# A block of counts turned into floats by ScalarE and VectorE together instead of by ScalarE alone

## The chip, the cores and the metric

The kernel runs on one core of a Trainium2 chip. The metric is the time of one execution on the device in microseconds (us). A profiled execution also has a span, from its first instruction to its last.

## The reference

A graph network of four stages over 3125 nodes of 32 features and 50,000 edges (src, dst). Each stage takes a layer-normalised, rectified copy `h` of the running `x` and adds its output to `x`:

```python
x = x + L0(h)   # degree-normalised sum: segment_sum(h[src] * norm, dst)
x = x + L1(h)   # 4 iterations: x' = relu(alpha1 * segment_sum(x'[src], dst) + bias)
x = x + L2(h)   # 3 gated layers: sigmoid/tanh of weighted segment sums times weight matrices
x = x + L3(h)   # spline convolution: 3 convolutions with trilinear basis weights per edge
```

All stages share the edges, so the sums of L0 and L1 are products with one 3125 x 3125 matrix: entry (s, d) counts the edges from s to d. L2 takes the same with the sums of the edge weights for entries.

## The kernel before, in words

The kernel first sorts the edges into groups, sums degrees, makes the first spline convolution, and then builds two dense matrices in DRAM, block by block: `adj`, 25 blocks of 125 x 3125 counts held as uint16, and `adjw`, the same with float32 weights. After that come five dense rounds (one for L0, four for L1), three layers (L2), and the rest of the spline stage.

A **dense round** multiplies the node features with all 25 blocks. For block number i (0 to 124 over the five rounds), SyncE loads the counts from DRAM into one of four buffers (`cring`, lines 435 to 439); ScalarE casts them into one of two float32 buffers (`ring`, `count_floats`, lines 995 to 1000) and signals `a_float`; TensorE waits for it and makes seven products of 448 or 437 columns (lines 749 to 762), and signals `a_used`. A cast waits until the product of the block two before it is done, a load until the cast of the block four before it is. A round ends when TensorE signals `dense_done`; then VectorE and ScalarE copy the sums out, TensorE transposes them, VectorE makes the next features, clears the sums and signals `agg_copied`, on which the next round begins.

**Messages** of the second spline convolution are laced into these rounds and into the layers: 228 pairs of edge groups, numbered b. `upto` and `LACE` (lines 82 and 83) say which b stand behind which block: in the dense rounds 23 for every 25 blocks, and none behind a round's first block. A message goes over all engines:

- GpSimd gathers two sets of 128 rows by indirect DMA (line 564) into one of six buffers (`XS`), and scatters the two results of the message five before it (`LAG`, lines 549 to 571). For this loop it waits on `x_turned` (a row buffer is free) and `x_msg` (a result is there).
- TensorE transposes the rows (`turn_rows(b + 1)`, line 728) and, behind that, makes two products (`knot_products(b)`, line 740).
- ScalarE picks the weights (`cell_weights`, line 981) and copies the transposed rows out of PSUM (line 993).
- VectorE multiplies the products with the basis (line 1391) and adds up (line 1397) in `messages(b)`, and signals `x_msg`.

Each engine's program is written out in one order. On ScalarE the cast of block j + 1 stands in front of what the messages behind block j need (`copies_back`, lines 1002 to 1016); on VectorE `laced` (line 1401) holds only the messages. Semaphores alone order the engines against one another.

Of the kernel before, what the change touches and what calls it, by code (L numbers as in the profile page):

```python
# [25 lines left out]
def gnn_kernel(nc, x, src, dst, edge_attr, edge_weight, node_vec, alpha1, alpha2, alpha3, alpha4,  # L26
               conv_w, conv_b, wc, bg, stn1_w, stn1_b, stn2_w, stn2_b, stn3_w, stn3_b, stn4_w,
               stn4_b, sconv_w, sconv_b, out):
    N = x.shape[0]
# [4 lines left out]
    NJ = N // NP  # L34
# [40 lines left out]
    RING = 4  # L75
# [3 lines left out]
    assert SIDE % 2 == 0 and GTURNS * 2 >= NJ * SIDE  # L79

    COUNTS = ROUNDS * NJ
    upto = [min(min(i, COUNTS) * 23 // 25 + max(i - COUNTS, 0) * 38 // 25, NPAIR) for i in range((ROUNDS + LAYERS) * NJ + 1)]
    LACE = [range(a, b) for a, b in zip(upto, upto[1:])]
    assert upto[-1] == NPAIR and E < 2 ** 16
# [6 lines left out]
    with ctx:  # L91
# [3 lines left out]
        def sem(name):  # L95
            return ctx.enter_context(nc.semaphore(name))
# [134 lines left out]
        ring = [arena[0:NP, U * 8 * H + n * N:U * 8 * H + (n + 1) * N] for n in range(2)] + \  # L231
            [hT[0:NP, 0:N], wide[0:NP, 0:N]]

        cring = [b[0:NP, n * (N + 1) // 2:(n + 1) * (N + 1) // 2].bitcast(U16)[:, 0:N] for b in (hT, wide) for n in range(2)]
# [54 lines left out]
        a_loaded = [sem(f"a_loaded{n}") for n in range(RING)]  # L289
        a_used = sem("a_used")  # L290
        c_loaded = [sem(f"c_loaded{n}") for n in range(RING)]
        a_float = sem("a_float")
        t_used = sem("t_used")
        t_landed = [sem(f"t_landed{n}") for n in range(TG)]
        dense_done = sem("dense_done")
# [71 lines left out]
        def _(sp):  # L367
# [66 lines left out]
            sp.wait_ge(edges_ready, 2)  # L434
            for i in range(COUNTS):
                if i >= RING:
                    sp.wait_ge(a_float, i - RING + 1)
                for p0, p1 in ((0, 112), (112, NP)):
                    sp.dma_start(cring[i % RING][p0:p1], adj[i % NJ, p0:p1]).then_inc(c_loaded[i % RING], 16)
            for m in range(LAYERS * NJ):  # L440

                if m < 2:
                    sp.wait_ge(a_float, COUNTS - m % 2)
                else:
                    sp.wait_ge(a_used, COUNTS + m - RING + 1)
                for p0, p1 in ((0, 112), (112, NP)):
                    sp.dma_start(wring[m % RING][p0:p1], adjw[m % NJ, p0:p1]).then_inc(a_loaded[m % RING], 16)
# [155 lines left out]
        def _(pe):  # L603
# [118 lines left out]
            def turn_rows(b):  # L722

                pe.wait_ge(x_landed[b % XS], 32 * (b // XS) + 32)
                if b >= 2:
                    pe.wait_ge(x_copied, b - 1)
                c = (2 + b % 2) * BANK
                pe.transpose(PS[:, c:c + P], xrow[:, b % XS].rearrange("p u f -> p (u f)"),
                             ident[:, :]).then_inc(x_turned, 1)

            def knot_products(b):

                pe.wait_ge(x_copied, b + 1)
                pe.wait_ge(w_copied, b + 1)
                if b >= 2:
                    pe.wait_ge(x_read, b - 1)
                for u in range(2):
                    c = (GSUM0 + 2 * (b % 2) + u) * BANK
                    half = slice(u * H, (u + 1) * H)
                    pe.matmul(PS[:, c:c + 8 * H], xT[half, b % 2, :], wcell[half, b % 2, :], start=True,  # L740
                              stop=True).then_inc(x_mm, 1)

            def blocks(k):

                pe.wait_ge(agg_copied, 4 + k)
                if k == 0:
                    pe.wait_ge(loaded_z, 32)
                    turn_rows(0)
                for j in range(NJ):
                    i = k * NJ + j  # L750
                    if i < COUNTS:
                        from_ = ring[i % 2]
                        pe.wait_ge(a_float, i + 1)
                    else:
                        w_ = i - COUNTS
                        from_ = wring[w_ % RING]
                        pe.wait_ge(a_loaded[w_ % RING], 32 * (w_ // RING) + 32)
                    for m, c, w in DPARTS:
                        o = PS[D * (m % 4):D * (m % 4) + D, (m // 4) * BANK:(m // 4) * BANK + w]
                        mm = pe.matmul(o, cur[:, j, :], from_[:, c:c + w], start=False, stop=True,  # L760
                                       skip_group_check=True)
                    mm.then_inc(a_used, 1)
                    for b in LACE[i]:
                        if b + 1 < NPAIR:
                            turn_rows(b + 1)
                        knot_products(b)

                pe.matmul(PS[0:1, 2 * BANK - 1:2 * BANK], zeros_l[:, 0:1], iota16[:, 0:1], start=True,
                          stop=True).then_inc(dense_done, 1)

            def layer_round(l):

                blocks(ROUNDS + l)
                n_mm[0] += 1
                pe.wait_ge(mm_ready, n_mm[0])
                pe.wait_ge(sum_copied, 2 * (ROUNDS + l + 1))

                done = LACE[(ROUNDS + l + 1) * NJ - 1].stop
                pe.wait_ge(x_read, done)
                pe.wait_ge(x_copied, min(done + 1, NPAIR))  # L780
                for j in range(NJ):
                    c = BANK * (j // 5) + 3 * D * (j % 5)
                    mm = pe.matmul(PS[0:NP, c:c + 3 * D], acc[0:D, j:N:NJ], gate_w[:, l].rearrange("i g o -> i (g o)"),
                                   start=True, stop=True)
                mm.then_inc(mm_done, 1)

            def dense_round(k):

                blocks(k)
                pe.wait_ge(sum_copied, 2 * (k + 1))  # L790
                for j in range(NJ):
                    c = D * j
                    mm = pe.transpose(PS[0:NP, c:c + D], acc[0:D, j:N:NJ], ident[0:D, 0:D])
                mm.then_inc(fold_done, 1)
# [135 lines left out]
        def _(act):  # L930
# [64 lines left out]
            def count_floats(i):  # L995

                act.wait_ge(c_loaded[i % RING], 32 * (i // RING) + 32)
                if i >= 2:
                    act.wait_ge(a_used, i - 1)
                nc.scalar.copy(ring[i % 2], cring[i % RING]).then_inc(a_float, 1)  # L1000

            def copies_back(k):

                if k == 0:
                    act.wait_ge(edges_ready, 2)
                    count_floats(0)

                    act.wait_ge(loaded_z, 32)
                    act.wait_ge(agg_copied, 4)
                    rows_back(0)  # L1010
                for j in range(NJ):
                    if k * NJ + j + 1 < COUNTS:
                        count_floats(k * NJ + j + 1)
                    for b in LACE[k * NJ + j]:
                        if b + 1 < NPAIR:
                            rows_back(b + 1)
# [6 lines left out]
            for stage in STAGES:  # L1023
# [15 lines left out]
                elif stage[0] == "dense":  # L1039
                    k = stage[1]  # L1040
# [9 lines left out]
                elif stage[0] == "layer":  # L1050
                    k = stage[1]
# [19 lines left out]
        def _(dve):  # L1071
            V = nc.vector
# [313 lines left out]
            def messages(b):  # L1386

                h = b % 2
                c = (GSUM0 + 2 * h) * BANK
                dve.wait_ge(x_mm, 2 * b + 2)  # L1390
                V.tensor_tensor(xprod[:, h], PS[:, c:c + 2 * BANK].rearrange("p (u c f) -> p u c f", u=2, f=H),  # L1391
                                basis2[:, 2 * b:2 * b + 2, :].unsqueeze(3).broadcast_to([P, 2, 8, H]),
                                ALU.mult).then_inc(x_read, 1)
                dve.wait_ge(x_read, b + 1)
                if b >= XS:
                    dve.wait_ge(x_sent[b % XS], 32 * (b // XS))
                V.tensor_reduce(xmsg[:, b % XS], xprod[:, h].rearrange("p u c f -> p u f c"), AX.X,  # L1397
                                ALU.add).then_inc(x_msg, 1)
                dve.wait_ge(x_msg, b + 1)

            def laced(k):

                for j in range(NJ):
                    for b in LACE[k * NJ + j]:
                        messages(b)

            def dense_round(k):

                link(V.memset(PS[:, 0:2 * BANK], 0.0))
                signal(agg_copied)  # L1410
                laced(k)
                dve.wait_ge(dense_done, k + 1)
                for m, c, w in DPARTS[:4]:
                    cp = V.tensor_copy(acc[0:D, c:c + w], PS[D * m:D * m + D, 0:w])
                cp.then_inc(sum_copied, 1)
                dve.wait_ge(fold_done, k + 1)
                for a in (0, BANK // D):
                    n = min(BANK // D, NJ - a)
                    CP(agg[:, a:a + n, :], PS[0:NP, D * a:D * (a + n)].rearrange("p (j d) -> p j d", d=D))
# [356 lines left out]
```

## Time and profile before

| | |
|---|---|
| median of 3 runs | 5058.62 us (5058.59 to 5062.62) |
| profiled execution, its own time | 5059.9 us |
| its span | 5058.2 us |
| TensorE products busy | 3233.5 us (64%) |
| VectorE busy | 3096.2 us (61%) |
| GpSimd busy | 2699.8 us (53%) |
| ScalarE busy | 1103.8 us (22%) |

In the rows, PE is TensorE, PEld its weight load, DVE VectorE, ACT ScalarE, POOL GpSimd, SP SyncE. L1000 is line 1000 of the kernel. Times in a timeline are counted from the start of the span, and what stands in brackets is the idle time of the engine just before the instruction and what ended it. "issue" there is time in which the engine waited for nothing that the profile shows. A row that ends in x14 merges fourteen instructions. Waiting and issuing are not counted as busy, so a busy share is not the share of the time in which an engine is free.

### The profile page before, as it was taken

The numbers are of one execution on the slowest core, as the hardware profiler recorded it, in microseconds if no ns is written. First come the engines' busy times: TensorE is split into PE (matmuls) and PEld (weight loads), VectorE is DVE, ScalarE is ACT, GpSimd is POOL, SyncE is SP. The second block draws the span as 40 slices with busy tenths as digits, with TensorE's granted clock in tenths as the row PEclk, the third lists the DMA queues.
The fourth block names the chain that finished last, engine by engine and source line by source line (L and its number), as shares of the span: only waits on it lengthen the run. The fifth ranks groups of instructions, "written<-read, shape, count | busy, mean of one in ns | idle before, by whom it ended". The sixth has DMA issues, their size and how long they took to land. (4 is left out here: it accounts for less than half of the span.)

```text
span 5058.2 us, 68306 instructions
## 1 busy us (share of the span) xinstructions
PE 3233.5 (64%) x15973; PEld 2113.0 (42%) x15974; DVE 3096.2 (61%) x5279; ACT 1103.8 (22%) x1869; POOL 2699.8 (53%) x2557
## 2 busy tenths in 40 slices
PE   2443392567888888666665656658759999923333
PEld 2222392556656666322221121228636666623332
DVE  7999876656666666666666656663323333366666
ACT  0000000001111111488886333320012222200000
POOL 1588878777400000267777767540067772067776
PEclk9555555769999999889998777765555555555555
DMA  3000003002222122567778979752126666523333
GB/s 153 2 4 4 3 3 50 2 2 65 70 63 63 59 63 63 127 172 184 185 185 203 234 177 217 188 122 61 36 68 193 195 195 191 185 76 91 90 92 85
DMA packets 205982, 533.62 MB, mean 105 GB/s; under 512 B 99068, under 2 KB 115327, under 8 KB 181765
## 3 DMA queue, kind: packets, MB, share of 16 engines
q1 hardware_dynamic: 116248, 428.53, 30.3%
q0 software_dynamic: 87696, 89.40, 8.6%
q10 hardware_dynamic: 1872, 13.63, 0.6%
q8 instruction: 85, 1.39, 0.1%
q14 instruction: 81, 0.66, 0.1%
HBM read 309.02 MB, written 222.31 MB: 105 GB/s over the span
## 5 line engine op out<-in xcount | busy, mean ns | idle before, releaser
L564 POOL DMA_INDIRECT arena<-tab_h,cdst x456 | 443.0, 971 | 896.4 <-issue 890.7
L703 PE MATMUL PS<-arena 128*125 x4032 | 655.4, 307 | 66.6 <-issue 29.8
L593 POOL DMA_INDIRECT arena<-tab_z,row x416 | 458.5, 1102 | 362.6 <-DVEq L1083 230.3
L577 POOL DMA_INDIRECT basis<-tab_t,row x416 | 401.8, 966 | 447.8 <-DMA tab_t<-t 321.4
L531 POOL DMA_INDIRECT rows_dram<-acc,early x392 | 503.2, 1284 | 194.0 <-issue 121.7
L703 PEld LDWEIGHTS PS<-arena 128*125 x4032 | 512.6, 137 | 199.9 <-issue 193.6
L553 POOL DMA_INDIRECT msgs<-arena,crow x456 | 451.6, 990 | 236.6 <-issue 132.7
L1391 DVE TENSOR_TENSOR arena<-PS,basis 128x1024 f32<-128x1024 f32 x228 | 279.2, 1225 | 389.5 <-PE PS L740 387.8
L540 POOL DMA_INDIRECT rows_cell<-wide,early x392 | 420.7, 1073 | 123.7 <-issue 123.4
L851 PE MATMUL PS<-wb 128*125 128x32 f32 x832 | 195.8, 398 | 404.4 <-DVEq L1569 404.4
L1397 DVE TENSOR_REDUCE arena<-arena 128x128 f32<-128x1024 f32 x228 | 443.4, 1945 | 7.9
L760 PE MATMUL PS<-arena,cur 125*32 125x448 f32 (+1 forms) x2268 | 315.5, 616 | 186.0 <-ACT arena L1000 142.8
L1368 DVE TENSOR_SCALAR arena<-iota,dstg 128x626 f16 x504 | 197.0, 391 | 320.8 <-issue 162.1
L892 PE MATMUL PS<-wb,hcur 32*125 32x512 f32 x500 | 378.1, 906 | 14.9 <-DVE hcur L1607 9.1
L1373 DVE TENSOR_SCALAR arena<-iota_k,pay,basis 128x126 f16 x1512 | 385.7, 319 | 0.0
L851 PEld LDWEIGHTS PS<-wb 128*125 128x125 f32 x832 | 182.5, 326 | 418.4 <-issue 418.4
L981 ACT COPY iota<-wb 64x256 f32 x912 | 322.9, 400 | 130.5 <-PE PS L740 126.7
L740 PE MATMUL PS<-iota,arena 64*128 64x512 f32 x912 | 294.4, 726 | 0.0
L1599 DVE TENSOR_TENSOR pay<-basis,PS 128x12 f32<-128x12 f32 x104 | 17.5, 168 | 411.4 <-PE PS L872 358.1
L1030 ACT CAST acc<-PS 125x626 uint16<-125x626 f32 x125 | 85.1, 681 | 790.4 <-PE PS L708 790.4
L760 PEld LDWEIGHTS PS<-arena,cur 125*32 125x32 f32 x2268 | 72.0, 118 | 431.6 <-ACT arena L1000 235.2
L654 PE MATMUL PS<-arena 128*125 128x75 f32 x784 | 179.6, 425 | 106.1 <-DVE arena L1329 105.8
(261 smaller groups left out, 5335.3 us busy)
## 6 DMA issues: line engine op xcount, KB each, us to landing
tab_z<-arena SPq DMA_DIRECT2D x100, 1120.0 KB
arena<-adjw SPq DMA_DIRECT2D x37, 1367.2 KB
hT<-adj SPq DMA_DIRECT2D x63, 683.6 KB
wide<-adj SPq DMA_DIRECT2D x62, 683.6 KB
adjw<-acc SPq DMA_DIRECT2D x125, 273.4 KB
wide<-adjw SPq DMA_DIRECT2D x19, 1367.2 KB
hT<-adjw SPq DMA_DIRECT2D x19, 1367.2 KB
adj<-acc SPq DMA_DIRECT2D x125, 136.7 KB
```

The costliest lines, as they stand in the source:

```text
L531: nc.gpsimd.indirect_dma_start(out=rows_dram, out_offset=bass.IndirectOffsetOnAxis(ap=pos_i[:, t:t + 1], axis=0), in_=pay0[:, t, :], in_of ...
L540: nc.gpsimd.indirect_dma_start(out=rows_cell, out_offset=bass.IndirectOffsetOnAxis(ap=pos2_i[:, t:t + 1], axis=0), in_=pay20[:, t, :], in_ ...
L553: nc.gpsimd.indirect_dma_start(out=msgs, out_offset=bass.IndirectOffsetOnAxis(ap=crow[:, 2 * b + u:2 * b + u + 1], axis=0), in_=xmsg[:, b ...
L564: nc.gpsimd.indirect_dma_start(out=xrow[:, b % XS, u, :], out_offset=None, in_=tab_h, in_offset=bass.IndirectOffsetOnAxis(ap=cdst[:, 2 * b ...
L577: nc.gpsimd.indirect_dma_start(out=trow[:, g, :], out_offset=None, in_=tab_t, in_offset=bass.IndirectOffsetOnAxis(ap=row2[:, g:g + 1], axi ...
L593: nc.gpsimd.indirect_dma_start(out=raw[:, b * B + u, 0:2 * SIDES * D], out_offset=None, in_=tab_z, in_offset=bass.IndirectOffsetOnAxis(ap= ...
L703: mm = pe.matmul(PS[0:NP, at:at + HW], asrc[:, bass.ds(slot * (4 * LW) + l * LW, NP)], ahot[:, bass.ds(slot * (2 * HW) + n * HW, HW)], sta ...
L760: mm = pe.matmul(o, cur[:, j, :], from_[:, c:c + w], start=False, stop=True, skip_group_check=True)
L851: mm = pe.matmul(PS[0:NP, bass.ds(group[b * B + u] * D, D)], grq[:, b, u, :], gmsg[:, b, u, 0:D], start=False, stop=False, skip_group_chec ...
L892: mm = pe.matmul(PS[0:NP, c:c + (k1 - k0) * D], hcur[0:D, :], wz[0:D, plane * KS * KS + k0:plane * KS * KS + k1, :], start=True, stop=True)
L1373: one = V.tensor_scalar(asrc[:, bass.ds(slot * (4 * LW) + (l + 1) * LW, LW)], iota_k[:], pay[:, bass.ds(g, 1), 0], wsplit[:, l, bass.ds(g, ...
L1397: V.tensor_reduce(xmsg[:, b % XS], xprod[:, h].rearrange("p u c f -> p u f c"), AX.X, ALU.add).then_inc(x_msg, 1)
```

## The change

`SHARE` is three fifths of the 3125 columns, 1875. ScalarE casts columns 0 to 1874 of a block, VectorE columns 1875 to 3124 (1250 of them), and VectorE signals `a_float_v` for its part. TensorE's product, and SyncE's loads into `cring` and into the buffers of the layers, wait for both signals. On VectorE, the cast of block j + 1 stands in front of the messages behind block j, as on ScalarE, and the cast of the very first block stands in front of the first round.

```diff
+    SHARE = N * 3 // 5
...
-        a_float = sem("a_float")
+        a_float, a_float_v = sem("a_float"), sem("a_float_v")
...
                 if i >= RING:
                     sp.wait_ge(a_float, i - RING + 1)
+                    sp.wait_ge(a_float_v, i - RING + 1)
...
                 if m < 2:
                     sp.wait_ge(a_float, COUNTS - m % 2)
+                    sp.wait_ge(a_float_v, COUNTS - m % 2)
...
                         pe.wait_ge(a_float, i + 1)
+                        pe.wait_ge(a_float_v, i + 1)
...
-                nc.scalar.copy(ring[i % 2], cring[i % RING]).then_inc(a_float, 1)
+                nc.scalar.copy(ring[i % 2][:, 0:SHARE], cring[i % RING][:, 0:SHARE]).then_inc(a_float, 1)
...
+            def count_floats(i):
+
+                dve.wait_ge(c_loaded[i % RING], 32 * (i // RING) + 32)
+                if i >= 2:
+                    dve.wait_ge(a_used, i - 1)
+                V.tensor_copy(ring[i % 2][:, SHARE:N], cring[i % RING][:, SHARE:N]).then_inc(a_float_v, 1)
+
             def laced(k):
 
+                if k == 0:
+                    count_floats(0)
                 for j in range(NJ):
+                    if k * NJ + j + 1 < COUNTS:
+                        count_floats(k * NJ + j + 1)
                     for b in LACE[k * NJ + j]:
                         messages(b)
```

## Rows read from the trace of the kernel before

**Rows 1.** Windows: length, busy us (count) of PE, PEld, DVE, ACT, POOL; clock; DMA.

```profile
2105.00:2717.00 612.00, 403.73 (x2431) 128.39 (x2431) 399.91 (x278) 540.42 (x720) 442.74 (x452) 0.91 0.73 184
2717.00:3367.00 650.00, 390.93 (x1742) 124.63 (x1742) 400.51 (x284) 202.19 (x582) 446.15 (x456) 0.74 0.85 203
```

**Rows 2.** Waits from 2105 to 2717 us: us in total, times, longest.

```profile
PE PS L760 <- ACT arena L1000: 142.8, 102, 2.7
...
POOL msgs L553 <- DVE arena L1397: 36.0, 14, 13.2
```

**Rows 3.** Timeline, ScalarE in the second dense round: start us, us, instruction [idle before].

```profile
2314.91 2.80 ACT L1000 CAST arena<-wide 125x3125 f32<-125x3125 uint16 x1
...
2319.35 2.80 ACT L1000 CAST arena<-hT 125x3125 f32<-125x3125 uint16 x1
```

**Rows 4.** Timeline, GpSimd there: first gathers of two successive messages.

```profile
2316.74 0.97 POOL L564 DMA_INDIRECT arena<-tab_h,cdst  x1 [0.30 <-issue]
...
2321.87 0.97 POOL L564 DMA_INDIRECT arena<-tab_h,cdst  x1 [0.30 <-issue]
```

**Rows 5.** Timeline, end of the second dense round to the first message of the fourth.

```profile
2348.18 0.33 PE L728 MATMUL PS<-ident,arena 128*128 128x128 f32 x1 [2.07 <-DMA arena<-tab_h,cdst]
...
2366.43 4.87 PE L760 MATMUL PS<-arena,cur 125*32 125x448 f32 x28 [4.84 <-DVEq L1083]
...
2376.18 1.00 POOL L553 DMA_INDIRECT msgs<-arena,crow  x1 [5.72 <-DVE arena L1397]
...
2488.94 5.05 PE L760 MATMUL PS<-arena,cur 125*32 125x448 f32 x28 [4.84 <-DVEq L1083]
...
2498.87 1.00 POOL L553 DMA_INDIRECT msgs<-arena,crow  x1 [4.62 <-DVE arena L1397]
```

**Rows 6.** Groups by shape, 2105 to 2717 us: busy us, mean ns, idle before.

```profile
L1397 DVE TENSOR_REDUCE arena<-arena 128x128 f32<-128x1024 f32 x114 | 226.3, 1985 | 3.9
...
L564 POOL DMA_INDIRECT arena<-tab_h,cdst x230 | 223.5, 972 | 70.1 <-issue 66.5 <-PE PS L728 3.7
...
L553 POOL DMA_INDIRECT msgs<-arena,crow x222 | 219.9, 990 | 99.5 <-issue 63.5 <-DVE arena L1397 36.0
...
L981 ACT COPY iota<-wb 64x256 f32 x464 | 163.9, 400 | 1.4
...
L1391 DVE TENSOR_TENSOR arena<-PS,basis 128x1024 f32<-128x1024 f32 x115 | 140.8, 1225 | 183.8 <-PE PS L740 183.4
```

**Rows 7.** Timeline, GpSimd and VectorE before the spline stage.

```profile
801.56 0.96 POOL L540 DMA_INDIRECT rows_cell<-wide,early  x1 [0.30 <-issue]
...
807.83 0.38 DVE L1088 CAST basis<-basis 128x416 f32<-128x416 bf16 x1
...
810.61 0.81 DVE L1087 TENSOR_SCALAR arena<-pay 128x1248 f32<-128x1248 f32 x1
810.67 1.71 POOL L540 DMA_INDIRECT rows_cell<-wide,early  x1 [0.30 <-issue]
811.46 0.81 DVE L1087 TENSOR_SCALAR arena<-arena 128x1248 f32<-128x1248 f32 x1
...
815.29 1.46 DVE L1085 TENSOR_TENSOR arena<-arena 128x1248 f32<-128x1248 f32 x1
```

**Rows 8.** Timeline, GpSimd and VectorE at two round boundaries.

```profile
2238.23 1.22 POOL L564 DMA_INDIRECT arena<-tab_h,cdst  x1 [0.30 <-issue]
...
2238.75 0.58 DVE L1087 TENSOR_SCALAR h<-h 125x800 f32<-125x800 f32 x1
...
2737.33 0.97 POOL L553 DMA_INDIRECT msgs<-arena,crow  x1 [0.30 <-issue]
...
2738.09 0.59 DVE L1087 TENSOR_SCALAR h<-h 125x800 f32<-125x800 f32 x1
...
2739.74 0.58 DVE L1088 COPY cur<-hs 125x800 f32<-125x800 f32 x1
2739.89 1.26 POOL L564 DMA_INDIRECT arena<-tab_h,cdst  x1 [0.31 <-issue]
```

## The prediction

> **What bounds the kernel now.** I read the windows first, then the waits of the stretch that the change touches, then the order of time on ScalarE, on GpSimd (POOL) and at a round's end.
>
> The counts are turned into floats only in the five dense rounds, which fill the stretch from 2105 to 2717 us [rows 1]: 612 us, in which ScalarE is busy for 540.4, GpSimd for 442.7, TensorE for 403.7 and VectorE (DVE) for 399.9. ScalarE looks like the bound, and the waits seem to say so: TensorE's dense products stood 142.8 us waiting for the cast of L1000 [rows 2]. In order of time the same: two casts begin at 2314.91 and 2319.35, one turn of 4.44 us, of which the cast is 2.80 [rows 3].
>
> The second row of [rows 2] spoils that reading. GpSimd waited for VectorE's messages only 36.0 us in the whole stretch. Its busy share hides this, since the pause of 0.30 us that it makes in front of each of its indirect DMAs is not counted as busy. One message is two gathers and two scatters: the gather pair that begins at 2316.74 is followed by the next at 2321.87 [rows 4], so GpSimd needs 5.13 us a message. A round has 25 blocks and 23 messages, and 23 x 5.13 = 118.0 us. The first products of two successive rounds begin at 2366.43 and 2488.94 [rows 5], 122.5 us apart. What is left, 4.5 us, is the stall in which GpSimd has run through its lead (six row buffers, scatters five messages behind) and waits for the round's first message: 5.72 us at 2376.18 and 4.62 at 2498.87 [rows 5]. At the end of the round before, TensorE was waiting for a gather and not for a cast: L728 at 2348.18 had stood 2.07 us for the DMA [rows 5]. So the rows are made by two loops that are nearly equal. ScalarE's turn is shorter than GpSimd's and catches up within a round; then GpSimd sets the pace, and over the boundary it only pays back a lead.
>
> **ScalarE's part.** From 256 columns at 400 ns [rows 6] and 3125 at 2797 (2.80 in [rows 3]) a column costs 0.836 ns and an instruction 0.186 us. 1875 columns make 1.75 us: 1.05 us less a block, 125 times, 131 us of ScalarE's time. Its turn falls from 4.44 to 3.4 us. I count this as nothing, since the round is held by GpSimd's 118.0 us plus the stall. The stall doesn't shrink: it ends with the first message of the round, for which TensorE has to make two dense products (4.87 us in the row at 2366.43 [rows 5]) from blocks cast before the round began.
>
> **VectorE's part.** It gains 125 casts of 1250 columns, uint16 to float32, SBUF to SBUF. A cast from a 2-byte to a 4-byte type took 0.38 us for 416 columns [rows 7], two columns a cycle; a tensor_scalar of 1248 columns took 0.81 and a product of two tensors, one column a cycle, 1.46 [rows 7]. I take 0.81, the row that the cast row points to, and keep 1.46 as the upper end. A message costs VectorE 1.225 + 1.985 = 3.21 us [rows 6]; with the cast 4.02 us a block, under GpSimd's 5.13. Behind each cast the block's message is queued on VectorE, and for it GpSimd's scatter and TensorE's next product wait; in GpSimd's pace VectorE has 1.1 us of slack, so this is hidden. The cast's own wait, for the dense product two blocks back, has ended before VectorE is through with the message in front of it. At a round's start VectorE casts the second block while TensorE is at the first of the two dense products (4.87 us for both); that hides 0.81 and would hide 1.46. TensorE and SyncE get one wait more a block, each for a cast that ends no later than the old one in its turn; a count load still has the time of three blocks, 3 x 4.44 = 13 us. None of this adds to the path.
>
> **What the cast does to GpSimd.** Here is the price. An undisturbed indirect DMA takes 0.96 to 0.97 us on GpSimd [rows 7, 8]. At 810.67 one took 1.71: a tensor_scalar of 0.81 us had begun 0.06 earlier and a second began at 811.46; the DMA ended at 812.38, 0.11 behind the second [rows 7]. At the round boundaries, with no other long operation across them: the gather at 2238.23 took 1.22, ending 0.12 behind a tensor_scalar that ran from 2238.75 to 2239.33; the one at 2739.89 took 1.26, ending 0.83 behind a copy that was running when it began (2739.74 to 2740.32); the scatter at 2737.33, with a tensor_scalar beginning 0.76 into it, took its 0.97 [rows 8]. VectorE's operations kept their 0.58 to 0.81. So GpSimd needs something that a two-column operation holds at two points of each DMA, at its start (0.83 then remain) and some 0.8 us in (0.12 remain).
>
> From these offsets I estimate the delay for a cast of 0.81 that begins at a time f after a DMA's start, DMAs being 1.27 apart. For f from 0.04 to about 0.75 it covers the late point, and the DMA ends at f + 0.81 + 0.12 instead of 0.97: a delay of f - 0.04, 0.36 in the middle. For f from 0.75 to 1.27 it is running when the next DMA begins, which ends at f + 0.81 + 0.83 instead of 2.24: f - 0.60, 0.41 in the middle. Over all f: (0.71 x 0.36 + 0.52 x 0.41) / 1.27 = 0.37 us a cast. The ends are 0 (a cast that just fits between two points) and 0.71. Less than nothing is excluded, since no part of GpSimd's own work goes.
>
> Of a round's 25 casts some three meet GpSimd in its lead, in front of the stall, where a delay only eats the stall. So 22 x 5 = 110 casts count: 110 x 0.37 = 41 us. GpSimd's loop becomes 5.13 + 0.37 x 22/23 = 5.48 us a message, still the longest; what is late next is again the gather. Nothing behind the dense rounds takes this back: the layers wait for the last round's result, and all the rest for the layers. The profiled execution took 5059.9 us (span 5058.2), 1.3 over the median of 5058.62. 5059.9 + 41 = 5101.
>
> The Trainium skill, "SBUF — State Buffer", section "Who interferes with whom", says that VectorE and GpSimd share a port pair, and that whichever instruction issues first keeps it for its whole length while the other fully blocks. By that a cast beginning inside a DMA would wait, not the DMA. [Rows 8] show the DMA at 2238.23 lengthened by an operation that began 0.52 us into it, which speaks against the rule in this form; its result is the first rival.
>
> **The rivals.** *VectorE gives way:* the cast waits for GpSimd's DMA to end. VectorE's turn is then at most 3.21 + 0.81 + 0.97 = 4.99 us, still under 5.13, and GpSimd is untouched: 5060, not slower, within 4 us. It decides by which of the two is lengthened when a cast falls inside a DMA. For it: the scatter at 2737.33 lost nothing. Against it: [rows 7, 8] otherwise. That is the case the skill's rule describes.
>
> *The cast runs at one column a cycle:* 1.46 us and no contention. VectorE's turn is 3.21 + 1.46 + two gaps of 0.03 = 4.73, 0.29 over the 4.44 that ScalarE set; 23 x 0.29 = 6.7 a round, less about 1 that TensorE already waited for gathers at the ends: 6 x 5 = 30, 5090. Against it: the 0.38 us row.
>
> *ScalarE is the bound after all:* the turn falls from 4.44 to VectorE's 4.05, 0.39 x 23 x 5 = 45 us faster, 5015. For it: the 142.8 us. Against it: GpSimd's 118.0 of 122.5 us a round. It would need the stalls to vanish, and all of them in the stretch are 36.0 us [rows 2].
>
> **How the numbers follow.** The forecast has 0.70 (5101; its own bounds, 0.08 to 0.71 us a cast, give 5069 to 5138). VectorE gives way 0.14, one column a cycle 0.10, ScalarE the bound 0.06. A measurement of this kernel can tell about 0.2%, 10 us, from no change. Faster is the last rival, 0.06; the same is the first, 0.14; slower is the forecast and the second, 0.80. The range from 5068 to 5138 leaves out those 0.20.
>
> **What would show it.** L1000 at 1.75 us and VectorE casts at 0.81. L564 and L553 in the dense stretch, 443.4 us together [rows 6], at about 484, with durations of 1.1 to 1.7 us among them, and each long one with a cast across its start or its late part. The distance between rounds, 122.5, at about 130.6. TensorE's 142.8 us for L1000 mostly gone and its waits at L728 for gathers grown in their place. The stretch of the layers still 650 us [rows 1]. The prediction is wrong if L564 and L553 keep 0.97 and 0.99 us, if the casts are longer than 0.81, or if rounds get shorter than 122 us.

## The result, and the profile after

The changed kernel takes 5099.56 us (median of 4 runs, 5099.1 to 5101.05), the kernel before 5060.62 beside it: a ratio of 1.0083 [1.0069, 1.0096]. It is slower, and 1.4 us from the forecast of 5101. The profiled execution took 5099.1 us (span 5097.4).

The windows, as in [rows 1], cut at the end of the last dense round:

```profile
2105.00:2757.00 652.00, 435.93 (x2430) 140.81 (x2430) 493.88 (x403) 411.97 (x719) 477.12 (x459) 0.85 0.70 178
2757.00:3407.00 650.00, 390.25 (x1745) 125.85 (x1743) 397.76 (x282) 202.45 (x582) 438.01 (x449) 0.73 0.84 199
```

The dense stretch grew from 612 to 652 us and the layers' stretch still has 650. ScalarE lost 128 us of work in the first and VectorE gained 94, yet the number to look at is GpSimd's, whose program was not touched: 477.1 us for 442.7 (459 instructions instead of 452 fall into the longer window). The waits of that stretch, as in [rows 2]:

```profile
PE PS L731 <- DMA arena<-tab_h,cdst: 102.5, 38, 26.1
...
PE PS L764 <- DVE arena L1410: 68.5, 63, 2.6
...
POOL msgs L556 <- DVE arena L1401: 38.3, 10, 11.5
...
PE PS L764 <- ACT arena L1004: 10.6, 10, 1.3
```

TensorE's 142.8 us for ScalarE's cast have become 10.6. In their place it waits 68.5 us for VectorE's cast (L1410) and 102.5 for gathered rows (L731, which was L728). Groups by shape, as in [rows 6]:

```profile
L567 POOL DMA_INDIRECT arena<-tab_h,cdst x235 | 241.6, 1028 | 71.6 <-issue 65.8 <-PE PS L731 5.8
L556 POOL DMA_INDIRECT msgs<-arena,crow x224 | 236.0, 1053 | 103.6 <-issue 65.3 <-DVE arena L1401 38.3
L1401 DVE TENSOR_REDUCE arena<-arena 128x128 f32<-128x1024 f32 x114 | 219.3, 1924 | 3.9
...
L1004 ACT CAST arena<-wide 125x1875 f32<-125x1875 uint16 x62 | 108.8, 1754 | 28.7 <-PE PS L764 27.4
...
L1410 DVE CAST arena<-hT 125x1250 f32<-125x1250 uint16 x63 | 54.8, 871 | 12.6 <-DMA hT<-adj 5.8 <-PE PS L764 4.5 <-DVE PS L1424 0.4
L1410 DVE CAST arena<-wide 125x1250 f32<-125x1250 uint16 x62 | 53.7, 868 | 12.6 <-PE PS L764 9.9 <-DVE PS L1424 0.8
```

ScalarE's cast takes the 1.75 us forecast, and VectorE's own message work is no longer than it was (L1401: 1924 ns, 1985 before). The mean gather went from 972 to 1028 ns and the mean scatter from 990 to 1053. Which ones were lengthened is seen in the timeline of GpSimd and VectorE in the second dense round, around the times of [rows 4]:

```profile
2309.50 1.00 POOL L556 DMA_INDIRECT msgs<-arena,crow  x1 [0.30 <-issue]
2310.11 1.00 DVE L1410 CAST arena<-hT 125x1250 f32<-125x1250 uint16 x1
2310.80 1.15 POOL L556 DMA_INDIRECT msgs<-arena,crow  x1 [0.31 <-issue]
...
2316.10 1.36 POOL L556 DMA_INDIRECT msgs<-arena,crow  x1 [0.30 <-issue]
...
2316.53 0.81 DVE L1410 CAST arena<-hT 125x1250 f32<-125x1250 uint16 x1
```

The cast at 2316.53 begins 0.43 into a scatter; the scatter ends 0.12 behind the cast and takes 1.36 for 0.97. The cast at 2310.11 begins 0.61 into one: that scatter keeps its time, the cast itself takes 1.00 instead of 0.81, and the next scatter ends 0.84 behind it and takes 1.15.

GpSimd's time can be added up. From its first scatter in round 0 to its first in layer 0 it runs 460 indirect DMAs, makes a pause of 0.30 us in front of each, and stalls for the first message of rounds 1 to 4 and of layer 0. The table sets this against the distance from the first product of round 0 to the first product of layer 0. The column "rest" is what is left of that distance: the pauses, 138.7 to 138.8 us in every kernel, and 0.8 to 2.2 us at the two ends, since a first scatter doesn't follow the first product at the same distance everywhere. In us, for the kernels below (the last three columns are the whole distance, the last round alone, and the ratio to the kernel before):

| kernel | 460 DMAs | stalls, rounds 1-4 | stall, layer 0 | rest | distance | last round | ratio |
|---|---|---|---|---|---|---|---|
| before | 453.4 | 27.8 | 10.7 | 139.6 | 631.5 | 105.1 | |
| changed | 478.9 | 31.5 | 18.9 | 140.9 | 670.2 | 117.2 | 1.0083 [1.0069, 1.0096] |
| relief alone | 452.2 | 28.5 | 19.7 | 139.8 | 640.2 | 112.9 | 1.0007 [0.9994, 1.0020] |
| both cast | 487.0 | 29.6 | 20.8 | 139.6 | 676.9 | 119.5 | 1.0086 [1.0056, 1.0116] |
| one column a cycle | 451.0 | 39.1 | 20.6 | 140.0 | 650.8 | 113.4 | 1.0036 [1.0023, 1.0048] |
| split, small loads | 478.1 | 21.2 | 22.4 | 140.2 | 661.9 | 119.8 | 1.0055 [1.0038, 1.0071] |
| one caster, small loads | 452.2 | 23.9 | 20.7 | 140.0 | 636.8 | 113.7 | 0.9999 [0.9987, 1.0011] |
| split, weights held | 476.8 | 37.9 | 10.5 | 140.4 | 665.6 | 109.6 | 1.0071 [1.0047, 1.0095] |
| relief alone, weights held | 454.2 | 27.6 | 12.2 | 140.3 | 634.3 | 106.5 | 1.0007 [0.9997, 1.0018] |

Of the 38.7 us between the first two rows, 25.5 are longer DMAs, 11.9 longer stalls (8.3 of them in front of layer 0), and 1.3 lie at the ends; the pauses are the same.

### The profile page after: what moved, and what is told of

It reads as the page before. It is cut to its first block and busy times, and to the rows that moved or that the text cites. A ratio compares the mean times of both kernels' runs of the same rounds, so it can differ in the third digit from the quotient of the medians.

```text
span 5097.4 us, 68689 instructions
## 1 busy us (share of the span) xinstructions
PE 3266.5 (64%) x15973; PEld 2130.7 (42%) x15974; DVE 3191.0 (63%) x5404; ACT 975.9 (19%) x1869; POOL 2722.5 (53%) x2557
## 5 line engine op out<-in xcount | busy, mean ns | idle before, releaser
L567 POOL DMA_INDIRECT arena<-tab_h,cdst x456 | 456.3, 1001 | 897.5 <-issue 889.6
L556 POOL DMA_INDIRECT msgs<-arena,crow x456 | 464.3, 1018 | 251.0 <-issue 132.7
L1401 DVE TENSOR_REDUCE arena<-arena 128x128 f32<-128x1024 f32 x228 | 436.4, 1914 | 7.8
L764 PE MATMUL PS<-arena,cur 125*32 125x448 f32 (+1 forms) x2268 | 326.5, 634 | 122.6 <-DVE arena L1410 68.5
L743 PE MATMUL PS<-iota,arena 64*128 64x512 f32 x912 | 311.0, 764 | 0.0
L731 PE MATMUL PS<-ident,arena 128*128 128x128 f32 x228 | 84.0, 368 | 296.0 <-DMA arena<-tab_h,cdst 295.6
L731 PEld LDWEIGHTS PS<-ident,arena 128*128 128x128 f32 x228 | 34.4, 151 | 498.8 <-DMA arena<-tab_h,cdst 398.5
```

What stands on the lines that cost most here:

```text
L556: nc.gpsimd.indirect_dma_start(out=msgs, out_offset=bass.IndirectOffsetOnAxis(ap=crow[:, 2 * b + u:2 * b + u + 1], axis=0), in_=xmsg[:, b ...
L567: nc.gpsimd.indirect_dma_start(out=xrow[:, b % XS, u, :], out_offset=None, in_=tab_h, in_offset=bass.IndirectOffsetOnAxis(ap=cdst[:, 2 * b ...
```

## The experiments

Each starts from the kernel before or from the changed one and keeps the other lines. An expectation has missed where none of its ranges holds what was measured.

**Relief alone.** ScalarE casts three fifths, nobody the rest: those columns are zeroed once and stay so.

```diff
-nc.scalar.copy(ring[i % 2], cring[i % RING]).then_inc(a_float, 1)
+nc.scalar.copy(ring[i % 2][:, 0:N * 3 // 5], cring[i % RING][:, 0:N * 3 // 5]).then_inc(a_float, 1)
```

> ScalarE casts its 1875 columns as after the change, VectorE casts nothing: the last 1250 columns of each block are left out, so the time tells only what ScalarE's relief is worth by itself. Theory (GpSimd's message loop sets the pace of the dense rounds): no gain, 5055 to 5070 us, indirect DMAs at their 0.97 and 0.99 us, TensorE's waits for the cast mostly gone and its waits for gathers grown in their place. Rival (ScalarE's cast is the bound): about 105 us off 125 blocks at most, 5015 us or less. Second rival (what cost time after the change is that faster casts bunch the count loads, so that gathers land later): 5070 to 5100, near the changed kernel, with the DMAs unlengthened.

Ratio 1.0007 [0.9994, 1.0020], no gain. The median of 5072.56 us, with 5064.03 for the kernel before beside it, lies just inside the range of the second rival, and that rival is right in one place, the last round. The waits of the kernel before that [rows 2] leaves out, then the window of this run and its waits:

```profile
PE PS L728 <- DMA arena<-tab_h,cdst: 35.5, 12, 26.3
```

```profile
2105.00:2730.00 625.00, 437.37 (x2431) 135.13 (x2431) 394.53 (x280) 411.99 (x720) 452.00 (x461) 0.84 0.75 187
```

```profile
PE PS L728 <- DMA arena<-tab_h,cdst: 145.8, 66, 25.7
...
POOL msgs L553 <- DVE arena L1397: 35.2, 10, 13.8
...
PE PS L760 <- ACT arena L1000: 5.0, 11, 0.7
```

The wait that named ScalarE is gone and most of the time stands at the gathers: 142.8 + 35.5 us before, 5.0 + 145.8 now. The products took up what is missing: TensorE was busy for 437.4 us instead of 403.7, at a mean granted clock of 0.84 instead of 0.91. Rounds 0 to 3 kept their length all the same, so the lower clock of the changed kernel (0.85, with 435.9 us of products) isn't its price either. The last round grew from 105.1 to 112.9, which nothing in my prediction explained.

**Both cast.** ScalarE casts all 3125 columns as before, and VectorE casts 1250 more into a buffer that nobody reads; then the same with 2500.

```diff
-V.tensor_copy(ring[i % 2][:, SHARE:N], cring[i % RING][:, SHARE:N]).then_inc(a_float_v, 1)
+dve.wait_ge(a_float_v, i)
+V.tensor_copy(early[0:NP, 0:1250], cring[i % RING][:, N - 1250:N]).then_inc(a_float_v, 1)
```

> ScalarE casts all 3125 columns as before, VectorE casts the same 1250 columns as well, into a buffer that nobody reads: the cost on VectorE and GpSimd without the relief. Theory: the indirect DMAs in the dense rounds grow by some 26 us in all as after the change, and the time is 5080 to 5100 us; the relief was worth nothing. Rival (the relief hid a part of the cost): 5120 us or more. Rival (the cast costs nothing on GpSimd and the loss came with the shorter casts): 5060.

> As the one with both casts, but VectorE casts 2500 columns in vain, about 1.46 us instead of 0.81. Theory: the delay for GpSimd grows with the cast's length: by the two points in each DMA a cast of 1.46 us always covers at least one of them, some 0.5 to 0.7 us a cast on GpSimd and the rest on VectorE, 5120 to 5160 us. Rival (VectorE gives way, no contention): VectorE's turn 4.7 us against GpSimd's 5.13, 5060 to 5090.

With 1250 columns 1.0086 [1.0056, 1.0116], the changed kernel's ratio, though ScalarE had no relief: the price is VectorE's cast. The median of 5109.73 us lies between the ranges of the theory and of the first rival, so that expectation missed. With 2500 columns 1.0222 [1.0198, 1.0245], a median of 5179.16 us, above the 5120 to 5160 expected. Its timeline shows why:

```profile
2300.95 1.00 POOL L556 DMA_INDIRECT msgs<-arena,crow  x1 [0.30 <-issue]
...
2301.68 1.52 DVE L1411 CAST early<-wide 125x2500 f32<-125x2500 uint16 x1
2302.25 1.80 POOL L556 DMA_INDIRECT msgs<-arena,crow  x1 [0.31 <-issue]
...
2333.05 1.76 POOL L556 DMA_INDIRECT msgs<-arena,crow  x1 [0.30 <-issue]
2333.23 1.46 DVE L1411 CAST early<-hT 125x2500 f32<-125x2500 uint16 x1
```

The first cast begins 0.73 into a scatter, which keeps its time, and the next takes 1.80 us for 0.97. The second begins 0.18 into one, and that scatter ends 0.12 behind it and takes 1.76. 57 of the 125 casts begin 0.6 to 0.8 into a DMA; there the short cast cost GpSimd about 0.2 us, and the long one costs some 0.8. By the ratios the long cast costs 112 us over 125 casts, 0.90 each, and the short one 44, 0.35 each; by the 460 DMAs alone, 553.7 and 487.0 us, it is 0.80 and 0.27.

**One column a cycle.** The change with another operation on VectorE: a reduction over one element, 600 columns in 0.78 us; ScalarE takes 2525 in 2.30.

```diff
-SHARE = N * 3 // 5
+SHARE = N - 600
-V.tensor_copy(ring[i % 2][:, SHARE:N], cring[i % RING][:, SHARE:N]).then_inc(a_float_v, 1)
+V.tensor_reduce(ring[i % 2][:, SHARE:N], cring[i % RING][:, SHARE:N].unsqueeze(2), AX.X, ALU.add).then_inc(a_float_v, 1)
```

> VectorE casts 600 columns with a tensor_reduce over an axis of length 1, one column a cycle: about 0.80 us, as long as the cast of 1250 columns that ran two columns a cycle; ScalarE casts the other 2525 columns, about 2.30 us. VectorE is held as long as after the change and the messages stand behind the cast in the same order. Theory (the loss is contention of the two-column cast with GpSimd's indirect DMAs): the DMAs keep 0.97 and 0.99 us and the time is 5055 to 5070. Rival (the loss is the wait of the messages behind the cast in VectorE's order): near the changed kernel, 5090 to 5105, with the DMAs unlengthened.

Ratio 1.0036 [1.0023, 1.0048]. It takes VectorE as long as the split's 0.81, in the same place of the order. Its groups from 2105 to 2742 us:

```profile
L567 POOL DMA_INDIRECT arena<-tab_h,cdst x235 | 228.4, 972 | 71.6 <-issue 70.1 <-PE PS L731 1.5
L556 POOL DMA_INDIRECT msgs<-arena,crow x228 | 225.4, 989 | 112.2 <-issue 66.5 <-DVE arena L1401 45.7
...
L1410 DVE TENSOR_REDUCE arena<-hT 125x600 f32<-125x600 uint16 x63 | 49.0, 779 | 13.0 <-DMA hT<-adj 6.1 <-PE PS L764 4.6 <-DVE PS L1424 0.4
```

972 and 989 ns: the DMAs are back at [rows 6]. So it is not VectorE's time or order that lengthens them but the two-column operation. That VectorE converts fewer columns this way doesn't explain it: L1397, a reduction that reads 1024 columns in 1.99 us for every message, runs beside the 0.97 and 0.99 of [rows 6]. The Trainium skill, "SBUF — State Buffer", section "Who interferes with whom", says that a reduction never contends with GpSimd on this chip; these rows agree. But the kernel, with a median of 5083.77 us, lands between my two expectations: the stalls rose by 21 us, 10 of them in front of layer 0. Something else had changed.

**Small loads.** A count load behind the first few moves 256 of its 3125 columns (the rest of the block holds older counts); once with the split, once with ScalarE alone.

```diff
-sp.dma_start(cring[i % RING][p0:p1], adj[i % NJ, p0:p1]).then_inc(c_loaded[i % RING], 16)
+w = N if i < RING else 256
+sp.dma_start(cring[i % RING][p0:p1, 0:w], adj[i % NJ, p0:p1, 0:w]).then_inc(c_loaded[i % RING], 16)
```

> The changed kernel, but from the fifth block on only 256 of the 3125 columns of a block of counts are loaded (the casts then convert old data in the other columns): the loads are taken away from the gathers' path, all else stays. Theory (two costs: some 26 us of lengthened indirect DMAs, and some 12 us in which the last gathers of the rounds land late behind count loads and the layers' weight loads): the DMAs stay as long as after the change, rounds 0 to 3 get some 1 to 4 us shorter each, the last one keeps its extra 8 us, which come from the weight loads; 5085 to 5097 us. Rival (late landing has nothing to do with the loads): as the changed kernel, 5097 to 5103.

> The kernel before with the same cut of the count loads. ScalarE's turn of 4.44 us stays and GpSimd's 5.13 us a message too. Theory: 5050 to 5062 us, at most 2 us a round from gathers that land sooner. Rival (count loads hold up the gathers in the kernel before already): 5045 or less.

5088.63 us with the split and 5058.91 without, where the kernels with whole loads take 5099.56 and 5060.62 (the ratios in the table are each to a kernel before that ran beside). In the table the two differ by 25.0 us of distance, by 25.9 in the DMAs, and by under a microsecond in all else together. Freed from the count loads, the split costs up to layer 0 what its lengthened DMAs cost. The groups of the split, then of the one caster, 2105 to 2742 us:

```profile
L557 POOL DMA_INDIRECT msgs<-arena,crow x223 | 238.5, 1069 | 92.6 <-issue 66.5 <-DVE arena L1402 26.1
L568 POOL DMA_INDIRECT arena<-tab_h,cdst x233 | 236.0, 1013 | 71.0 <-issue 63.4 <-PE PS L732 7.6
```

```profile
L565 POOL DMA_INDIRECT arena<-tab_h,cdst x240 | 234.0, 975 | 73.2 <-issue 69.8 <-PE PS L729 3.3
...
L554 POOL DMA_INDIRECT msgs<-arena,crow x230 | 227.7, 990 | 98.0 <-issue 66.2 <-DVE arena L1398 31.8
```

The stalls go with the time from the end of the issue of a round's last gather to TensorE's turn of it. Over rounds 0 to 3 that is 12.6 us in all before, 16.5 in the changed kernel, 20.2 with one column a cycle, and 7.1 and 7.6 with small loads; the stalls that follow are 27.8, 31.5, 39.1, 21.2 and 23.9. So the count loads hold up gathers. The cast's place in VectorE's order is not what makes these stalls: with small loads they are no longer with the split than without it.

**Weights held.** In the changed kernel the last round ends so (TensorE, GpSimd and SyncE's queue, in order of time):

```profile
2743.86 0.76 SPq L450 DMA_DIRECT2D wide<-adjw  x2
...
2744.71 1.05 SPq L450 DMA_DIRECT2D hT<-adjw  x2
...
2745.81 1.74 SPq L450 DMA_DIRECT2D arena<-adjw  x4
...
2746.21 0.96 POOL L567 DMA_INDIRECT arena<-tab_h,cdst  x1 [0.30 <-issue]
...
2755.36 0.48 PE L731 MATMUL PS<-ident,arena 128*128 128x128 f32 x1 [8.95 <-DMA arena<-tab_h,cdst]
```

The issue of the round's last gather ended at 2747.17 (2746.21 + 0.96) and TensorE turned it at 2755.36, 8.2 us later, after a wait of 8.95; in the four rounds before, this took 3.1 to 5.1. Before that gather SyncE had issued two weight loads for the layers (125x3125 floats each, in two DMAs), set free by the last casts, and beside it two more. In the kernel before the same place reads:

```profile
2712.45 0.96 POOL L564 DMA_INDIRECT arena<-tab_h,cdst  x1 [0.30 <-issue]
...
2713.35 0.76 SPq L447 DMA_DIRECT2D wide<-adjw  x2
...
2715.01 0.33 PE L728 MATMUL PS<-ident,arena 128*128 128x128 f32 x1
```

The loads began when the last gather was all but out (2712.45 + 0.96), and TensorE turned it 1.6 later without a wait. This order hangs on less than a microsecond, and ScalarE's relief is not needed to upset it: with ScalarE alone and small loads the first weight load is issued 0.6 before the last gather's issue ends, that gather is turned 8.6 behind it, and the last round has 113.7 us; with both casts, where GpSimd comes later, it has 119.5. In the experiment the first of these loads waits until TensorE has turned the last message of the rounds; once with the change whole, once with the relief alone.

```diff
 sp.wait_ge(a_float, COUNTS - m % 2)
+sp.wait_ge(x_turned, upto[COUNTS] + 1)
```

> The changed kernel, whole, with one wait more: SyncE issues the layers' first weight load only when TensorE has turned the last gathered message that the rounds use (116 of them), where the changed kernel issues it as soon as the count blocks' last casts are done. Theory (of the 38 us that the change costs, about 25 are GpSimd's lengthened indirect DMAs and about 8 lie in the last round, where these loads stand in front of the last gathers): the last round falls from 117 to about 109-110 us from its first product to its end, the stall of GpSimd's scatters at the start of the layers from 19 to about 11 us, and the kernel from 5099.6 to 5089-5094. Rival (the last round is long because GpSimd's lateness has added up by then, whatever SyncE loads): 5097-5102, the last round still 115 us or more. Second rival (the layers pay for the held load: the first product of layer 0 waits for its weights): over 5102.

> The kernel before with ScalarE casting the first three fifths alone (the other columns are zeroed once and stay so) and the layers' first weight load held until the last message of the rounds is turned. Theory (ScalarE's relief by itself is worth nothing, and the 8 us that the last round lost in the run with the relief alone were the early weight loads): rounds 0 to 3 as in that run, the last round near 105 us instead of 112.9, and the kernel 5058-5068, the kernel before at 5061-5064. Rival (the relief is worth 8 us or more that the weight loads have hidden): 5045-5055. Rival (the last round is long for another reason): 5068-5075.

In the last round it did what was expected. With the split:

```profile
2750.93 0.33 PE L732 MATMUL PS<-ident,arena 128*128 128x128 f32 x1 [0.52 <-DMA arena<-tab_h,cdst]
...
2751.32 0.76 SPq L451 DMA_DIRECT2D wide<-adjw  x2
```

0.52 us of wait for 8.95, a last round of 109.6 us for 117.2, and 10.5 us of stall in front of layer 0 for 18.9. With the relief alone the last round went from 112.9 to 106.5. The time followed only in part. The split came to 5097.05 (5084.08 to 5099.54), not to 5089 to 5094: the time that the first rival gave, with a last round that speaks against it. In its profiled execution the stalls of rounds 1 to 4, which this wait does not touch, were 37.9 us instead of 31.5, so that the distance fell by 4.6 and not by 8; and behind the first product of layer 0 it took 5.9 us more than the changed kernel's. Up to the last round the two programs are the same, so such a difference can come from one execution to the next, but with one profile of each this is not shown; nor is it shown that the held loads cost nothing in the layers. The relief alone came to 1.0007 as without the wait: that relief is worth nothing holds also when this cost is gone.

**Twelve buffers.** XS from 6 to 12 and LAG from 5 to 11 (the added buffers lie in memory that is dead by then), so that GpSimd may run twelve messages ahead; with ScalarE alone, with the split, and with the one-column split.

```diff
-    XS = 6
-    LAG = 5
+    XS = 12
+    LAG = 11
```

> The kernel before with twelve row and twelve result buffers instead of six and scatters eleven messages behind instead of five, in memory that is free in this stretch; every engine's work is the same. GpSimd can run 56 us ahead instead of 26. Theory (GpSimd's loop with its stalls at the boundaries holds the dense rounds and the layers): the three stalls at the layers' boundaries, 10.65, 25.3 and 29.9 us, all but go, the dense rounds come down to ScalarE's 105.1 + 16.8 us, 0.6 less each; 4990 to 5015 us. Rival (VectorE, TensorE or ScalarE hold the rounds and the layers): 5055 to 5065.

> The changed kernel with the same twelve buffers. Theory: GpSimd's loop, 118 us a round and some 5 us of lengthened DMAs, is now without a stall and runs at about the 122 us that ScalarE alone allows, so the split costs less here, 0 to 25 us over the same buffers without it: 4995 to 5035 us. Rival (with the stalls gone ScalarE is the bound, and its relief now pays): faster than the twelve buffers without the split, by up to 20 us.

> Twelve message buffers, and the split with VectorE taking the last 600 columns by an operation that goes at one column a cycle (0.78 us), ScalarE the first 2525 (2.3 us). Theory (the end is set by GpSimd's queue through rounds and layers together: with twelve buffers the two-column split paid 21 us of longer indirect DMAs and got 20 us of stalls back, so both came to 5014; without the lengthening the same relief is kept): indirect DMAs of the rounds at 0.98-0.99 us each instead of 1.03, a kernel of 4985-5003. Rival (with twelve buffers the layers' weight loads set the end, and what the rounds save is waited for there): 5008-5020, as with twelve buffers and either cast. Second rival (ScalarE at 2.3 us a cast still sets the rounds): rounds near 100 us and 5003-5015.

5015.05 us (0.9910 [0.9893, 0.9927]), 5013.96 (0.9914 [0.9897, 0.9931]) and 4992.21 (0.9871 [0.9851, 0.9891]). The first stands at the upper edge of what was expected. The third beats both kernels of this case. The waits of the dense stretch, in that order:

```profile
PE PS L765 <- ACT arena L1005: 148.9, 103, 2.7
...
PE PS L733 <- DMA arena<-tab_h,cdst: 26.7, 1, 26.7
...
POOL msgs L558 <- DVE row L1402: 13.3, 4, 4.5
```

```profile
PE PS L769 <- DVE arena L1415: 96.5, 91, 2.3
...
PE PS L736 <- DMA arena<-tab_h,cdst: 42.7, 8, 25.6
...
PE PS L769 <- ACT arena L1009: 11.4, 11, 1.0
```

```profile
PE PS L769 <- DVE arena L1415: 103.0, 103, 2.2
...
PE PS L736 <- DMA arena<-tab_h,cdst: 39.2, 6, 26.0
```

With ScalarE alone the gathers no longer hold TensorE inside a round (one wait, at the stage's start), every round takes 104.9 to 105.1 us, and ScalarE's cast is what ends its waits: now the 148.9 us mean what they say. With the split the first three rounds take 97.0, 97.7 and 98.6 us: the relief is real there; the last two take 109.7 and 109.9. The windows over rounds and layers show why its time is still the same (one kernel each, same order):

```profile
2105.00:2711.00 606.00, 401.83 (x2431) 128.12 (x2431) 399.75 (x278) 539.89 (x720) 453.40 (x462) 0.92 0.74 186
2711.00:3327.00 616.00, 382.69 (x1742) 123.58 (x1742) 403.91 (x287) 202.47 (x582) 442.47 (x446) 0.76 0.89 214
```

```profile
2105.00:2700.00 595.00, 406.96 (x2431) 137.77 (x2431) 490.35 (x403) 411.78 (x721) 459.02 (x447) 0.90 0.78 193
2700.00:3328.00 628.00, 383.82 (x1742) 122.88 (x1742) 403.21 (x287) 202.16 (x581) 455.89 (x462) 0.75 0.87 206
```

```profile
2105.00:2682.00 577.00, 400.13 (x2431) 136.54 (x2431) 483.00 (x403) 478.54 (x720) 440.36 (x449) 0.91 0.79 200
2682.00:3308.00 626.00, 388.25 (x1743) 124.47 (x1744) 404.46 (x288) 202.28 (x582) 456.46 (x463) 0.73 0.87 207
```

GpSimd is busy 895.9 us in 1222 with ScalarE alone, 914.9 in 1223 with the split, 896.8 in 1203 with the one-column split. Its stalls over rounds and layers are 50, 28 and 28 us. The two-column split buys 22 us of shorter stalls with 19 us of longer DMAs, and GpSimd, which has to go through rounds and layers in one queue, is as late as before at the end. With the reduction its DMAs have 0.99 us again in the rounds (1.03 with the cast), and the relief stays.

## Why the prediction came out right

The sign and the cause were right; the size came out by two errors against each other.

- **ScalarE's relief at nothing**: right, 1.0007 twice. At six buffers GpSimd holds the rounds, as forecast. The rival "ScalarE is the bound after all" needs the deeper buffers.
- **VectorE's part hidden, nothing added to the path**: the cast took 0.87 us on average instead of 0.81, which the prediction had named as a sign of being wrong. TensorE waits 68.5 us for it, and the split with small loads shows that this is off the path: up to layer 0 it costs no more than its DMAs. "None of this adds to the path" failed elsewhere: the last casts are now done ahead of the last gathers, because casts end sooner or because GpSimd comes later, and weight loads go out in front of those gathers. The relief alone lost 7.8 us in that round, and holding the loads gave back 6.4 there (7.6 with the split).
- **0.37 us a cast on GpSimd, 41 us**: the mechanism right, the term too large: 25.5 us, 0.20 a cast over 125. The offsets held: a cast beginning 0.3 to 0.5 into a DMA lengthened it by 0.27 to 0.46 (forecast f - 0.04), one beginning 0.9 to 1.1 lengthened the next by 0.29 to 0.49 (f - 0.60), but for one at 0.17. Two things failed. From 0.53 or so, not 0.75, the DMA escapes and the cast is the one that waits, which is the rival "VectorE gives way" for that part of a DMA. And I let casts begin anywhere with equal chance, while 71 of the 125 begin 0.6 to 0.8 into a DMA (counted over the timeline); there most casts took 0.87 to 0.95 and the next DMA lost 0.16 to 0.21. The lower bound of 0.08 us a cast was not worked out from anything.
- **Stalls unchanged**: wrong by 11.9 us. 8.3 of them are the stall in front of layer 0, which holding the weight loads brought back to 10.5. The rest goes with the later turn of the rounds' last gathers: with small loads the stalls of rounds 1 to 4 fall to 21 to 24 us, from 28 to 39 with whole ones; which load delays which gather was not tried.

So -15.5 from the third and +13.2 from the fourth (with 1.3 at the ends) leave the sum of 41 at 38.7. The row for GpSimd's DMAs, 477.6 us against the 484 forecast although it holds seven DMAs more, already told of the first, and the distance between the later rounds, 129.1 to 131.5 against 130.6, hid it.

## What to carry to other kernels

A wait that ends on an engine tells which of several loops came last, not that a faster engine helps: add up the next loop, pauses included, before giving it relief. An operation moved to VectorE is priced also by what it does to GpSimd's indirect DMAs, and of two operations that compute the same, the one that leaves them alone can be the better one at a smaller share (5014 against 4992 us here). A change that shifts one loop against another also moves the loads that wait for either; ask at each stage's end what such a load will overtake.

## What the runs showed of the hardware

An indirect DMA on GpSimd (0.97 us) and a two-column cast on VectorE delay each other by where they meet: a cast beginning 0.1 to 0.5 us into the DMA lengthens the DMA, which ends 0.12 behind it; one beginning at 0.6 to 0.8 waits itself by about 0.1, and the next DMA loses about 0.2; one that runs when the DMA begins makes it end 0.84 behind it. The Trainium skill's rule of "SBUF — State Buffer", section "Who interferes with whom", that whoever issues first keeps the port pair and the other blocks for the whole instruction, fits neither of the first two: the DMA issued first and lost, or the cast waited for less than the DMA's rest.

The one-column reduction left every one of those DMAs alone, and they left it alone: it took 0.77 to 0.78 us in all 125 cases, wherever in a DMA it began.

A large load issued in front of an indirect gather holds up its landing: the last gather of the rounds was turned 8.2 us behind its issue with weight loads in front of it and beside it, and 1.5 behind with these held back.
